# Graph convolutions followed by a top-2 expert layer: the expert tiles are split into two passes, and the first is interleaved with the last node blocks

**Profiler page.** The page is one execution under the profiler, slowest core; times in us unless marked ns, Lnnn a source line. Parts: engine busy times, 40 slices in busy tenths (PEclk is TensorE's granted clock), DMA queues, the critical chain, the costliest instruction groups (busy, mean ns, idle before and its releaser), DMA issues. The chain is left out here.

```text
span 1082.1 us, 21968 instructions
## 1 busy us (share of the span) xinstructions
PE 959.8 (89%) x8293; PEld 757.4 (70%) x8293; DVE 632.6 (58%) x1681; ACT 410.0 (38%) x742; POOL 250.9 (23%) x296
## 2 busy tenths in 40 slices
PE   4788999999997999999999999999993299999960
PEld 1667988898896888878888845555672177777750
DVE  7776787787780465550000004766677577777756
ACT  5575788777672010110000011222333033333325
POOL 2200000000000011110000002254555546566630
PEclk9799999999998999999999999989895599999995
DMA  8643556555437687774444725365523322222229
GB/s 271 203 179 142 206 205 234 211 204 212 175 146 264 215 282 240 235 290 145 150 153 153 246 79 205 101 234 191 169 70 138 98 62 85 82 85 81 85 74 331
DMA packets 96049, 187.45 MB, mean 173 GB/s; under 512 B 7102, under 2 KB 71102, under 8 KB 95686
## 3 DMA queue, kind: packets, MB, share of 16 engines
q1 hardware_dynamic: 74006, 125.37, 32.7%
q0 software_dynamic: 18272, 56.14, 15.4%
q10 hardware_dynamic: 3664, 4.47, 1.3%
HBM read 109.07 MB, written 76.88 MB: 172 GB/s over the span
## 5 line engine op out<-in xcount | busy, mean ns | idle before, releaser
L998 PE MATMUL ps<-region 128*128 128x257 f16 x1250 | 165.2, 273 | 0.0
L1024 PE MATMUL ps<-ef,blocks 125*128 125x257 f16 x1250 | 140.7, 274 | 7.4 <-DMA blocks<-counts_dst_side 7.4
L1043 PE MATMUL ps<-blocks,ef 125*128 125x512 f16 (+2 forms) x700 | 142.5, 365 | 1.1 <-DVE ef L1435 1.1
L961 PE MATMUL ps<-region 128*128 128x256 f16 x1250 | 140.1, 274 | 2.0 <-issue 2.0
L1024 PEld LDWEIGHTS ps<-ef,blocks 125*128 125x128 f16 x1250 | 122.5, 98 | 25.6 <-issue 7.6
L961 PEld LDWEIGHTS ps<-region 128*128 128x128 f16 x1250 | 122.7, 98 | 19.3 <-issue 2.2
L998 PEld LDWEIGHTS ps<-region 128*128 128x128 f16 x1250 | 115.1, 98 | 12.1
L695 ACT ACTIVATE region<-ps 128x500 f16<-128x500 f32 (+1 forms) x175 | 95.6, 546 | 62.8 <-PE ps L932 61.0
L1043 PEld LDWEIGHTS ps<-blocks,ef 125*128 125x128 f16 x700 | 69.6, 101 | 68.8 <-issue 4.3
L1262 DVE TENSOR_TENSOR blocks<-edge_cols,iota_h 128x1024 f16<-128x1024 f16 (+1 forms) x175 | 109.4, 625 | 0.0
L932 PE MATMUL ps<-blocks 128*128 128x125 f16 x1250 | 101.4, 220 | 8.5 <-DVE blocks L1262 6.2
(11 more groups left out here) (254 smaller groups left out, 1247.0 us busy)
## 6 DMA issues: line engine op xcount, KB each, us to landing
ounts_src_side_then_rows<-region SPq DMA_DIRECT2D x25, 800.0 KB, 4.5
counts_dst_side<-region SPq DMA_DIRECT2D x25, 800.0 KB, 3.3
region<-ounts_src_side_then_rows SPq DMA_DIRECT2D x25, 800.0 KB, 4.3
blocks<-counts_dst_side SPq DMA_DIRECT2D x10, 1664.0 KB, 9.4
stage<-L_ffn_W POOLq DMA_DIRECT2D x32, 512.0 KB, 5.4
blocks<-counts_dst_side SPq DMA_DIRECT2D x10, 1536.0 KB, 6.4
weights_split<-region POOLq DMA_DIRECT2D x16, 512.0 KB, 6.3
region<-weights_split POOLq DMA_DIRECT2D x16, 512.0 KB, 5.8
```

The costliest lines, as they stand in the source:

```text
L961: ins = e.matmul(ps[:, bank, 0:D], counts[:, a, :], feat[:, a, part * LOW:part * LOW + D], start=a == 0 and part == 0, stop=a == NT - 1 an ...
L998: ins = e.matmul(ps[:, 4 + s % 2, 0:n], counts[:, a, :], feat[:, a, at:at + n], start=a == 0 and at == 0, stop=a == NT - 1 and at == LOW, ...
L1024: ins = e.matmul(ps[:, node_bank(b0 + k), 0:n], blocks[0:SROWS, h % 3, s - s0, k * P:(k + 1) * P], ef[0:SROWS, s, at:at + n], start=s == 0 ...
L1043: ins = e.matmul(ps[:, 2 * (n % 2) + fb, 0:w], ef[0:SROWS, s, part * LOW + fb * P:part * LOW + (fb + 1) * P], blocks[0:SROWS, h % 3, s - s ...
```

**Starting point.**

| what | value |
|---|---|
| measured time, median of 3 runs (range) | 1081.94 us (1081.45 to 1083.9) |
| profiled execution: its own time / its span | 1083.9 us / 1082.1 us |
| TensorE matmul busy (PE) | 959.8 us, 89% |
| VectorE busy (DVE) | 632.6 us, 58% |
| ScalarE busy (ACT) | 410.0 us, 38% |
| GpSimd busy (POOL) | 250.9 us, 23% |
| mean granted TensorE clock | 0.941 |

**Reference program.**

```python
def _hypergraph_conv(x, hei, W, b, num_nodes, num_edges):
    src, he = hei[0], hei[1]
    xw = x @ W.T
    ...
    edge_feat = b_inv[:, None] * segment_sum(xw[src], he, num_segments=num_edges)
    out = d_inv[:, None] * segment_sum(edge_feat[he], src, num_segments=num_nodes)
    return out + b

out = _prelu(_hypergraph_conv(x, hyper_edge_index, W1, b1, N_NODES, N_HYPEREDGES), prelu_a)
out = _hypergraph_conv(out, hyper_edge_index, W2, b2, N_NODES, N_HYPEREDGES)
out = _prelu(out + x, prelu_a)
...
probs = softmax(xf @ gate_w + gate_b)
top2_vals, top2_idx = top_k(probs, 2)
cw = zeros((N, E)).at[arange(N)[:, None], top2_idx].add(top2_vals)
def step(acc, params):                       # over the 8 experts
    w1, bb1, w2, bb2, we = params
    h = gelu(xf @ w1 + bb1, approximate=False)
    return acc + we[:, None] * (h @ w2 + bb2), None
...
edge_index = stack([src, dst])
x = x + gnn(_layernorm(x), ..., edge_index)
x = x + ffn(_layernorm(x), ...)
```

**Patch.**

- `FIRST = 16`, `FTILES = 25`: row tiles 0 to 24 of the expert stage are full tiles out of the first 16 node tiles; the other 31 follow, with the rows that are left. A first, smaller dispatch is computed after the places of node tile 15; `vector_dispatch_rest` does the rest. There are 56 tiles as before.
- The end of block 5's places, all of block 6's layer, one gate for the last five node tiles (before: 3 and 2), their places and the second dispatch are cut into steps (generators); VectorE takes one or two steps in each of the first 24 tiles. TensorE, ScalarE and GpSimd have their parts at fixed tiles.
- The copy of the turned rows (`columns`) moves from VectorE to ScalarE. In pass one both results share one PSUM bank. The adding of the layer's rows to `xt` for the last two blocks, and the rest part of the last five tiles, move from GpSimd to VectorE.
- The first half block of counts is loaded after strip 16 is stored, not after the last strip. The bias rows of the experts are loaded earlier, those of the first layer in two pieces.
- In the third graph sum (before: L961) the high and the rest part are one matmul of 512 columns, not two of 256, and VectorE joins them with two operations.

```diff
+    FIRST = 16
+    FTILES = TOP * FIRST - (NE - 1)
...
+        SENDS_AT = {6: (16, 17), 7: (17, 18), 8: (18, 19), 9: (19, 20), 15: (20, 22), 16: (22, 24), 17: (24, 25)}
+        SECOND_AT = 19
...
+                if s == FIRST_HALF_AT:
+                    for b in range(2):
+                        e.wait_ge(s_dst_stored[b], 16 * ((HALVES[0][1] + 1 - b) // 2))
+                    e.wait_ge(s_words_stored, 32)
+                    first_half_block(e, s_block[0])
...
+            e.dma_start(b2rows, b2.rearrange("n d -> (n d)").partition_broadcast(P)).then_inc(s_b2_rows, 16)
             sync_blocks(e, 1)
+            early = HALVES[0][1] * FROW // 2 // H
+            b1_along = b1.rearrange("n h -> (n h)")
+            e.wait_ge(s_p2, 4 * NB - 1)
+            e.dma_start(b1rows[:, 0:early * H], b1_along[0:early * H].partition_broadcast(P)).then_inc(s_b1_rows, 16)
             e.wait_ge(s_p2, 4 * NB)
-            e.dma_start(b1rows, b1.rearrange("n h -> (n h)").partition_broadcast(P)).then_inc(s_b1_rows, 16)
+            e.dma_start(b1rows[:, early * H:], b1_along[early * H:].partition_broadcast(P)).then_inc(s_b1_rows, 16)
...
+            for bi in range(NB - 1):
...
+                    pool_send(e, *TILES[bi - 2])
             e.wait_ge(s_row_ids, 1)
-            e.wait_ge(s_p2, 4 * NB)
+            e.wait_ge(s_p2, 4 * NB - 2)
             for b in range(8):
-                e.wait_ge(s_sent[b], 16 * TOP * len(range(b, NT, 8)))
+                e.wait_ge(s_sent[b], 16 * TOP * len(range(b, FIRST, 8)))
             for t in range(AHEAD):
                 pool_gather(e, t)
             for t in range(ETILES):
-                if t + AHEAD < ETILES:
+                if t < FTILES:
+                    if t + AHEAD < FTILES:
+                        pool_gather(e, t + AHEAD)
+                elif t + AHEAD < ETILES:
                     pool_gather(e, t + AHEAD)
                 e.wait_ge(s_result_out, t + 1)
                 e.indirect_dma_start(out=picked_dram, out_offset=bass.IndirectOffsetOnAxis(ap=to_row[:, t % 8:t % 8 + 1], axis=0),
                                      in_=yo[:, t % 4, :], in_offset=None).then_inc(s_scattered[t % 4], 16)
+                if t in SENDS_AT:
+                    pool_send(e, *SENDS_AT[t])
+                if t == SECOND_AT:
+                    e.wait_ge(s_row_ids, 2)
+                    for b in range(8):
+                        e.wait_ge(s_sent[b], 16 * TOP * len(range(b, NT, 8)))
+                    for k in range(AHEAD):
+                        pool_gather(e, FTILES + k)
...
+            scalar_expert_columns(e, 0)
+            for t in range(ETILES + 1):
+                if t + 1 < ETILES:
+                    scalar_expert_columns(e, t + 1)
                 if 1 <= t <= ETILES:
                     b = (t - 1) % 2
                     e.wait_ge(s_hidden_turned, t)
                     if t >= 3:
                         e.wait_ge(s_result, t - 2)
                     e.activation(hcol[:, b, 0, :], ps[:, 2 + b, :], ACT.Copy, scale=sH[:, 0:1]).then_inc(s_hidden_high, 1)
-            e.wait_ge(s_offsets, 1)
+                if t < ETILES:
+                    b = t % 2
+                    e.wait_ge(s_biased, t + 1)
+                    e.activation(hid[:, b, :], hid[:, b, :], ACT.Gelu).then_inc(s_gelu, 1)
+                if t == 0:
+                    scalar_y_high(e, *TILES[NB - 2])
+                if t == 1:
+                    scalar_column_pair(e, a0 - 3, a0 - 1)
+                if t == 3:
+                    scalar_column_pair(e, a0 - 1, a0)
+                if t == 4:
+                    scalar_deviations_2(e, NB - 1)
+                if t == 7:
+                    scalar_column_pair(e, a0, a1)
+                if t == 9:
+                    scalar_gate(e, NGATE - 1)
+                if t == 12:
+                    scalar_y_high(e, a0, a1)
+            e.wait_ge(s_offsets, 2)
...
-                    for part in range(2):
-                        ins = e.matmul(ps[:, bank, 0:D], counts[:, a, :], feat[:, a, part * LOW:part * LOW + D],
-                                       start=a == 0 and part == 0, stop=a == NT - 1 and part == 1)
+                    ins = e.matmul(ps[:, bank, 0:2 * D], counts[:, a, :], feat[:, a, 0:2 * D], start=a == 0, stop=a == NT - 1)
...
+            if t < FTILES:
+                return ps[:, 4, t % 2 * D:(t % 2 + 1) * D]
+            return ps[:, 4 + t % 2, 0:D]
...
+            a0, a1 = TILES[NB - 1]
             e.wait_ge(s_offsets, 1)
             turn_rows(0)
+            tensor_weights(e, NB - 1)
             e.wait_ge(s_parts, 16 * 2 * NE)
             e.wait_ge(s_p2_out, 2 * NB)
             for t in range(ETILES + 2):
+                if t == FTILES:
+                    e.wait_ge(s_offsets, 2)
                 if t < ETILES:
                     hidden(t)
                 if t + 1 < ETILES:
...
                     turn_hidden(t - 1)
                 if t >= 2:
                     result(t - 2)
+                if t == 0:
+                    tensor_late_turns(e, a0 - 3, a0 - 1)
+                if t == 2:
+                    tensor_late_logits(e, a0 - 3, a0 - 1)
+                    tensor_late_turns(e, a0 - 1, a0)
+                if t == 4:
+                    tensor_late_logits(e, a0 - 1, a0)
+                if t == 6:
+                    tensor_late_turns(e, a0, a1)
+                if t == 8:
+                    tensor_late_logits(e, a0, a1)
+                if t == 13:
+                    tensor_ranks(e, NGATE - 1)
...
+                if 2 <= bi < NB - 1:
+                    for _ in vector_places(e, bi - 2, v, settle):
+                        pass
+                if bi == NB - 2:
+                    vector_dispatch(e, v, settle)
+            vector_experts(e, vector_tail(e, v, settle))
+            e.wait_ge(s_x_added, TILES[NB - 2][0])
...
+        def vector_both_rest(e, s, v, settle):
+
+            sums, inv = ps[0:SROWS, 6 + s % 2, :], binv[0:SROWS, s:s + 1]
+            e.wait_ge(s_high, NS + s + 1)
+            if s >= 2:
+                e.wait_ge(s_rest, NS + s - 1)
+            e.scalar_tensor_tensor(out=work[0:SROWS, s % 2, :], in0=sums[:, 0:D], scalar=inv, in1=ef[0:SROWS, s, 0:D],
+                                   op0=ALU.mult, op1=ALU.subtract).then_inc(vstep, v.one())
+            settle()
+            e.scalar_tensor_tensor(out=ef[0:SROWS, s, LOW:LOW + D], in0=sums[:, D:2 * D], scalar=inv, in1=work[0:SROWS, s % 2, :],
+                                   op0=ALU.mult, op1=ALU.add).then_inc(s_rest, 1)
...
+            if not by_pool:
+                for a in tiles:
+                    e.wait_ge(s_u, a + 1)
+                    e.tensor_tensor(xt[:, a, :], xt[:, a, :], work[:, a % 4, :], ALU.add).then_inc(vstep, v.one())
+                yield
+                settle()
...
+        def vector_tail(e, v, settle):
+
+            a0, a1 = TILES[NB - 1]
+            early_places = vector_places(e, NGATE - 2, v, settle)
+            layer = vector_second_layer(e, NB - 1, v, settle)
+            next(early_places)
+            yield
+            for _ in range(6):
+                next(layer)
+                yield
+            next(early_places)
+            yield
+            vector_y_rest(e, a0 - 3, a0 - 2)
+            yield
+            for _ in layer:
+                yield
+            for _ in early_places:
+                yield
+            vector_y_rest(e, a0 - 2, a0)
+            yield
+            gate = vector_gate(e, NGATE - 1, v, settle)
+            next(gate)
+            yield
+            yield
+            for _ in range(4):
+                next(gate)
+                yield
+            vector_y_rest(e, a0, a1)
+            yield
+            for _ in gate:
+                yield
+            for _ in vector_places(e, NGATE - 1, v, settle):
+                yield
+            for _ in vector_dispatch_rest(e, v, settle):
+                yield
...
+            next(tail)
+            e.wait_ge(s_row_ids, 1)
             target(0)
             for t in range(ETILES + 2):
                 if t < ETILES:
                     biased(t)
+                if t < FTILES - 1:
+                    next(tail, None)
+                if t == FTILES - 1:
+                    e.wait_ge(s_bounds, 1)
                 if t + 1 < ETILES:
-                    columns(t + 1)
                     target(t + 1)
                 if 1 <= t <= ETILES:
                     rest(t - 1)
+                if t < FTILES - 1 and t % TWICE:
+                    next(tail, None)
                 if t >= 2:
                     result(t - 2)
+                if t == FTILES - 2:
+                    assert next(tail, None) is None and next(tail, 1) == 1
```

More of the change, by code:

```diff
@@ L66, in gnn_moe_kernel @@
     HALVES = [(0, 13), (13, NS)]
+    GATES = [(b, 4) for b in range(0, NT - 5, 4)] + [(NT - 5, 5)]
+    GTILES = [(b0, b0 + bn) for b0, bn in GATES]
+    NGATE = len(GATES)
+    FIRST = 16
+    FTILES = TOP * FIRST - (NE - 1)
```

(74 more changed lines are left out.)

295 lines of the change are left out of this document (179 added, 116 removed).

**Predicted.** It took VectorE's chain to bound the stage between last graph sum and experts, TensorE the parts around it: 1081.9 - 37 + 11 + 4 - 6 - 1 = 1053, said as 1051 us for the old seam's idle time, range 1038 to 1062.

**Effect.** Faster: a run takes 2.7% less time than it did.

| | before | after |
|---|---|---|
| measured time, median (range) | 1082.44 us (1081.45 to 1083.9) | 1053.47 us (1052.71 to 1054.93) |
| span of the profiled execution | 1082.1 us | 1051.0 us |
| mean granted TensorE clock | 0.941 | 0.962 |

The ratio after/before is 0.9731, with a 95% interval from 0.9716 to 0.9746. The forecast was 1051 us, in a range from 1038 to 1062.

The account below looks back on a forecast made before the run.

Parts of the forecast that it names:

- 37 - 11 - 4 and 2 more: Last graph sum through experts: 37 us idle time removed, less 11 small products, less 4 bias rows and seam; old stage's seam also goes.
- TensorE's idle time of 37.4 us goes: From 800 to 860 us, between last graph sum and experts: TensorE's 37.4 us idle is the gain, less interleaving costs.
- A tile of pass one takes about 3.9 us, with VectorE and TensorE nearly balanced: 11 us in all: 24 interleaved expert tiles: VectorE 3.3 us, TensorE 3.5, waits make 3.9; small products charged 24 x 0.45 = 11 us.
- 4 us for the bias rows at the start and the seam between the passes: Expert stage: a cost of 4 us for bias rows at the start and the seam between the two passes.
- The earlier half block: 6 us: Before the third graph sum: removes up to 7.4 us of TensorE waiting for the counts; 6 us taken as gain.
- the wide matmul: 1 us: Third graph sum: the 512-column matmul moves the same columns where only 2.0 us is idle; gain 1 us.
- The way to the other side: 24 tiles of 5.2 us: Interleaved tiles: VectorE's in-order waits make them 5.2 us instead of 3.25, 47 us more, about 1084 us; slower: chance 0.04.

**Why the prediction was right, and what it left out.**

The forecast was 1051 us and the time is 1053.5, so direction and size were right. The main cause is the stretch between the last graph sum and the first expert product. TensorE stood idle for 37.4 of its 48.4 us; it is 2.8 us long now, and the expert products behind it take 18.5 us more, 206.6 in place of 188.1. But the forecast put this gain down to one thing, idle time refilled by interleaved tiles, and that is the smaller part. Three steps measured one after the other, each ratio or median beside a run of the old kernel on the same chip; the last three columns are from the traces, in us, and the third expert product is the first matmul group of the third tile:

| kernel | median, us | against the old kernel | end of last sum to third expert product | from there to end of last product | sum of the two |
|---|---|---|---|---|---|
| old | 1082.4 | | 55.3 | 181.2 | 236.5 |
| late work all ahead of the tiles, rows gathered after the second dispatch | 1071.3 | -12.2 | 42.8 | 187.8 | 230.6 |
| late work all ahead of the tiles, rows gathered early | 1059.5 | -22.2 | 35.7 | 181.7 | 217.4 |
| the change, interleaved | 1053.5 | -29.0 | 8.6 | 200.7 | 209.3 |

So the interleaving itself is worth 6 to 8 us. About 10 to 13 us come from the fact that the rows of the first tiles, all of them out of the first 16 node tiles, are gathered before VectorE's chain of late work ends: 7.1 us ahead of the third product, and 6.1 us behind it, where in the kernel with the late rows the gather of tile 6 comes too late and TensorE waits 3.7 us and then runs at the lower clock. And 12 us are there without either. The two small parts (the earlier load of the first half block, and the matmul of 512 columns in place of two of 256) are 4.9 of them: with these two alone put back the change takes 1058.4 us. The rest has two causes that the traces show and no run separates.

- VectorE's chain is shorter. Before, it runs from the end of the last sum at 811.1 to 853.0 us, 41.9 us; in the run with the late work ahead of the tiles and the rows gathered early from 807.4 to 839.9, 32.5 us. One gate and one set of places for five node tiles take 11.4 us there (821.3 to 832.7), where two of each take 16.7 in the old trace, and the dispatch of 31 tiles takes 7.1 us, where that of 56 takes 9.8.
- The first gather no longer waits for the last sends. In the old kernel the row ids are ready at 850.3 us and the first gather is issued at 855.4, because the two short sends of the last node tile land 5.0 and 6.0 us after their issue. The tiles of pass one need only the sends of the first 16 node tiles, so with the rows gathered after the second dispatch that gather is issued 0.3 us after the row ids. The forecast and the old trace's idle time both hold these 5 us, but they need no interleaving to go.

The last graph sum of the kernel with the late rows ended at 804.6 us, 3 us sooner than in the change with the same code ahead of it; so a part of the 12 us may be a difference between runs.

That the total came out within 2.5 us is in part luck. For the stretch and the tiles behind it the forecast has 37 - 11 - 4 and 2 more, a gain of 24 us, and the traces have 27.2. For the two small parts it has 7, and the last sum ends 3.6 us sooner. The forecast has no term for the clock: TensorE's small products of the last layer, gates and ranks took 10.5 us in the old stretch, where the granted clock was 0.53, and take 6.4 us now at 1.00. That makes up for a seam that costs more than twice its price.

Point by point:

- *TensorE's idle time of 37.4 us goes.* It went: 3.1 us are left between 800 and 860 us. What failed is the next step, that this idle time is the gain less what the interleaving costs. It took the old gap as what would stand there without the interleaving. The run with everything kept but the interleaving keeps 22.2 of 29.0 us.
- *A tile of pass one takes about 3.9 us, with VectorE and TensorE nearly balanced: 11 us in all.* The first 22 tiles take 82.2 us (810.3 to 892.5), 3.74 each, against 3.27 in pass two: 10.3 us. That was right. TensorE's own late products are 4.4 us of it; its waits for VectorE add up to 2.2 us in the whole pass. The balance is less tight than forecast: VectorE was busy for 2.9 us of each tile, not 3.3, and with the copy back on VectorE the median is 0.7 us higher, which that run can't tell from nothing.
- *4 us for the bias rows at the start and the seam between the passes.* This term was mis-sized and put in the wrong place. VectorE does wait 3.1 us for the bias rows, but TensorE waits less than 1 us at a time there. At the seam three tiles take 19.1 us (892.5 to 911.6) in place of 9.8, 9.2 us more: 5.9 us of waiting for gathered rows and about 3 us at the lower clock. The rows are late because GpSimd issues without a pause there (from 878.3 us, 1.3 us apart): the last five node tiles bring ten sends on top of a gather and a scatter for each tile. The gather of the last tile of pass one is issued at 898.9 us and lands 4.6 us later. With three gathers moved ahead of the sends the wait had the same length one tile later, and the time was 1053.0 us: the first gather of pass two has to wait until the last sends have landed, which now were issued 1.0 us later. In the old kernel and in all five traces of the interleaved one, the first gather that must wait for the last sends starts 5.3 to 5.4 us after GpSimd is done with them. With four additions put into GpSimd's queue the waits for rows grew only from 5.9 to 7.0 us and the time changed by less than its uncertainty. So the traces show a queue without a pause and behind it the landing of the last sends; what each would give back is open.
- *The earlier half block: 6 us, the wide matmul: 1 us.* TensorE's wait for the block fell by 3.8 us (7.4 to 3.6), the sum by 2.9 us (140.1 to 137.2), 6.7 together; with both put back the time rises by 4.9 us. So their sum is somewhat less than forecast, and the split is wrong. The last graph sum starts 6.0 us sooner and ends only 3.6 us sooner: the first dispatch now stands on VectorE ahead of a gate (786.2 to 789.8 us), and TensorE waits 5.1 us for that gate at 784.9 us.
- *The way to the other side: 24 tiles of 5.2 us.* It did not come; the 25 tiles took 101.3 us, 4.05 each, the seam included.

Joining the matmuls saved 2.9 us over 625 pairs, 4.6 ns each. The Trainium skill, in "TensorE: Matmul & The Clock Gate" under "Back-to-back issue gap", gives the gap of an isolated warm matmul of N columns as N / 2.4 ns and 2.5 ns more. By that, joining two of 256 columns would save some 1.6 us over 625 pairs, an estimate; the trace has more, and here each matmul that went took a weight load with it.

On the gathers, the Trainium skill says in "Perfetto Trace Analysis", under "DMA Instruction — SWDGE (GPSIMD)", that the profiled end is the end of descriptor generation and not of the data. The trace agrees: the gather that TensorE waits for is 1.00 us long on GpSimd and lands 4.57 us after its start.

**What to carry to other kernels.**

When a change both shortens a chain and fills the gap that it leaves, don't price it as the old gap: first work out what the gap would be with the chain as changed and the data fetched early, and credit the filling with the remainder less what it costs (here 27 us won, 19 given back). Look for dependent gathers that can be issued before a serial stage ends: here that was worth 10 to 13 us, and overlapping the stage on top of it 6 to 8. Count the issues of the engine that does the indirect DMAs where two streams meet, and ask what has to land before the next stream may start: here three gathers moved forward in a queue without a pause made the last sends later, and the wait only moved.

**What the runs showed of the hardware.**

- An indirect DMA of 128 rows holds GpSimd for 0.97 to 1.0 us, mostly, with 0.30 us between two of them, whether it gathers or scatters; the two sends of the last node tile, which has fewer rows, took 1.58 and 1.56 us.
- A send of 128 rows landed 2.4 to 2.5 us after its issue; the two of the node tile with 53 rows landed 5.0 and 6.0 us after it in the kernel before, and 5.0 and 6.1 us in the kernel after. The first gather that had to wait for them started 5.3 to 5.4 us after GpSimd was done with the last one, in the old kernel and in the five traces with interleaving.
- After 4.45 us of waiting for rows TensorE's next products ran at about half pace: 2.76 us for a group of 12 that takes 1.47, 2.43 for a group of six that takes 1.46. The granted clock of 900 to 910 us, the wait included, was 0.66, between the levels of 1.2 and 2.4 GHz. That stall cost about 2.8 us more than its length, one of 3.69 us in the kernel with the late rows 2.9 us, and one of 5.28 us in the kernel with the gathers moved only 1.3 us.
